# Weighted values in batches of one key half instead of two, with fewer P tiles and separate q/k and output buffers

## What was changed

`weighted_values` takes one key half of a head group at a time: 8 products, issued sixteen slots after the last tile of the half. The first half of a group starts the sums in `Ob`, the second, four slots later, ends them. The semaphore `PV_done` counts these batches, 28 for a sequence where it was 16 for head groups, and the waits on it are rewritten; V is overwritten once the batches before the last 16 are done. The P tiles go from 12 to 8. `qk32` gets a second buffer, so that the waits for its readers look one head group further back. `yc` is a buffer of its own instead of a name for `yb`, and `y_evacuate` no longer waits for the store.

```diff
--- before.py
+++ after.py
@@ -151,11 +151,9 @@
     return tiles_before(t, p) + tile_of(p, 2 * GROUP * hg + 2 * GROUP - 1)[3] + 1
 
 
-def group_of(tile):
-
-    seq, n = divmod(tile, 112)
-    p, n = (0, 2 * n) if n < 16 else (1 + (n - 16) // 32, (n - 16) % 32)
-    return (seq * PER_SEQ + p) * NGROUP + n // (2 * GROUP)
+def batches_before(t, p):
+
+    return t * 7 - (0, 3, 2, 1)[p]
 
 
 def key_chunks(p, qc):
@@ -577,14 +575,14 @@
         xa = sb("xa", [P, TILES, D], F32)
         xs = sb("xs", [P, 2, D], F16)
         xT = sb("xT", [P, 2, KD, STEP], F16)
-        qk32 = sb("qk32", [P, 2, STEP], F32)
+        qk32 = sb("qk32", [P, 2, 2, STEP], F32)
         qkp = sb("qkp", [P, NGROUP, 2, 2, STEP], F16)
 
 
         QK3 = W["QK3"]
         Q3, K3 = QK3[:, :, 0, :], QK3[:, :, 1:, :].rearrange("p h b n -> p h (b n)")
         V = sb("V", [P, SEQ // P, D], F32)
-        NSM, NPT = 3, 12
+        NSM, NPT = 3, 8
         Sm = sb("Sm", [P, NSM, WIN], F32)
         nmax = sb("nmax", [P, 2, TILES * GROUP], F32)
         sums = sb("sums", [P, 2, TILES * GROUP], F32)
@@ -604,7 +602,7 @@
         z_r = sb("z_r", [LR, STEP], F32)
         r32, sq32 = sb("r32", [P, 2, 2 * STEP], F32), sb("sq32", [P, 2, 2 * STEP], F32)
         r2 = sb("r2", [P, 2, KH, STEP], F16)
-        yc = yb
+        yc = sb("yc", [P, TILES, D], F32)
         lnst = sb("lnst", [P, 4, 6], F32)
         lnmv = sb("lnmv", [P, 4, 2], F32)
         lnve = sb("lnve", [P, 4, 1], F32)
@@ -757,23 +755,22 @@
                                    Q3[:, h, q0:q0 + width], start=True, stop=True, skip_group_check=True)
                 mm.then_inc(M["T_full"], 1)
 
-            def weighted_values(t, p, hg):
-                last = tile_of(p, 8 * hg + 2 * GROUP - 1)[3]
-                pe.wait_ge(M["T_masked"], tiles_before(t, p) + last + 1)
-                need(pe, M["OT_lo"], t * NGROUP + hg)
+            def weighted_values(t, p, hg, half):
+                n = tile_of(p, 8 * hg + half * GROUP + GROUP - 1)[3]
+                pe.wait_ge(M["T_masked"], tiles_before(t, p) + n + 1)
+                first = half == 0 or p == 0
+                if first:
+                    need(pe, M["OT_lo"], t * NGROUP + hg)
                 pe.wait_ge(M["A_free"], t * NA + V_POS[1] + 1)
-                now, past = p * TILES, (p - 1) * TILES
-                spans = [(now, 0, 0, STEP, 0), (now + 1, 2, P, P, 0)]
-                if p:
-                    spans = [(past + 1, 1, 0, STEP, GROUP), (past, 0, 0, P, GROUP)] + spans
-                for k, (c, blk, q0, width, back) in enumerate(spans):
+                c0 = (p - 1 + half) * TILES
+                spans = ((c0 + 1, 1, 0, STEP), (c0, 0, 0, P)) if half == 0 else ((c0, 0, 0, STEP), (c0 + 1, 2, P, P))
+                for k, (c, blk, q0, width) in enumerate(spans):
                     for r in range(GROUP):
                         h = hg * GROUP + r
-                        n = tiles_before(t, p) + last - back - GROUP + 1 + r
-                        src = PT[:, n % NPT].rearrange("p b n -> p (b n)")
+                        src = PT[:, (n - GROUP + 1 + r) % NPT].rearrange("p b n -> p (b n)")
                         mm = pe.matmul(Ob[r * HD:(r + 1) * HD, q0:q0 + width], V[:, c, h * HD:(h + 1) * HD],
-                                       src[:, blk * P:blk * P + width], start=(k == 0),
-                                       stop=(k == len(spans) - 1), skip_group_check=True)
+                                       src[:, blk * P:blk * P + width], start=(first and k == 0),
+                                       stop=(half == 1 and k == 1), skip_group_check=True)
                 mm.then_inc(M["PV_done"], 1)
 
             def product3(outp, a, b):
@@ -874,8 +871,8 @@
                     if it.has(0):
                         scores(it.t, it.p, s)
                     ok, t, p, i = lagged(it, s, LAG_PV)
-                    if ok and i % 8 == 7:
-                        weighted_values(t, p, i // 8)
+                    if ok and i % GROUP == GROUP - 1 and tile_of(p, i):
+                        weighted_values(t, p, i // 8, i // GROUP % 2)
                     for t, p, m in due(it, FF1_SLOT, s, 1, -1):
                         hidden_low_rank(t, m)
                     for t, p, (i, half) in due(it, V_SLOT, s, 0, 2):
@@ -923,14 +920,12 @@
             def exponentials_transposed(t, p, i):
                 hg, half, r, n = tile_of(p, i)
                 act.wait_ge(M["T_full"], tiles_before(t, p) + n + 1)
-                tile = tiles_before(t, p) + n
-                if tile >= NPT:
-                    act.wait_ge(M["PV_done"], group_of(tile - NPT) + 1)
-                act.activation(PT[:, tile % NPT].rearrange("p b n -> p (b n)"), Tb[:, 0:WIN], ACT.Exp,
+                need(act, M["PV_done"], batches_before(t, p) + n // GROUP - 1)
+                act.activation(PT[:, n % NPT].rearrange("p b n -> p (b n)"), Tb[:, 0:WIN], ACT.Exp,
                                bias=1.0, scale=c_score).then_inc(M["T_exp"], 1)
 
             def out_hi(t, p, hg):
-                act.wait_ge(M["PV_done"], t * NGROUP + hg + 1)
+                act.wait_ge(M["PV_done"], batches_before(t, p) + (2 * hg + 2 if p else hg + 1))
                 need(act, M["C_full"], (t - 1) * NC + 2)
                 act.activation(OT[:, 0, hg, :], Ob[:, 0:STEP], ACT.Copy).then_inc(M["OT_hi"], 1)
 
@@ -946,11 +941,11 @@
             def qk_bias(t, hg):
                 act.wait_ge(M["A_full"], t * NA + QK_POS[hg] + 1)
 
-                need(act, M["qk_hi_done"], t * NGROUP + hg)
-                need(act, M["qk_lo_done"], t * NGROUP + hg)
-                act.activation(qk32[:, 0], Ab[:, 0:STEP], ACT.Identity, bias=W["bqs"][:, 0, hg:hg + 1],
+                need(act, M["qk_hi_done"], t * NGROUP + hg - 1)
+                need(act, M["qk_lo_done"], t * NGROUP + hg - 1)
+                act.activation(qk32[:, hg % 2, 0], Ab[:, 0:STEP], ACT.Identity, bias=W["bqs"][:, 0, hg:hg + 1],
                                scale=c_q)
-                act.activation(qk32[:, 1], Ab[:, STEP:2 * STEP], ACT.Identity,
+                act.activation(qk32[:, hg % 2, 1], Ab[:, STEP:2 * STEP], ACT.Identity,
                                bias=W["bqs"][:, 1, hg:hg + 1], scale=c_k).then_inc(M["A_free"], 1)
 
             def b_hi(t, i):
@@ -1070,7 +1065,7 @@
 
             def v_evacuate(t, p, i):
                 v.wait_ge(M["A_full"], t * NA + V_POS[i] + 1)
-                need(v, M["PV_done"], (t - 2) * NGROUP)
+                need(v, M["PV_done"], batches_before(t, p) - 16)
                 v.scalar_tensor_tensor(V[:, p * TILES + i, :], Ab[:, :], W["c"][:, 2:3], W["bv"][:],
                                        ALU.mult, ALU.add).then_inc(M["A_free"], 1)
 
@@ -1078,11 +1073,10 @@
                 v.wait_ge(M["A_free"], t * NA + QK_POS[hg] + 1)
 
                 need(v, M[f"stacked{hg}"], t * 3 * GROUP * 16)
-                v.tensor_copy(qkp[:, hg, :, 0], qk32[:]).then_inc(M["qk_hi_done"], 1)
+                v.tensor_copy(qkp[:, hg, :, 0], qk32[:, hg % 2]).then_inc(M["qk_hi_done"], 1)
 
             def y_evacuate(t, i):
                 v.wait_ge(M["C_full"], t * NC + i + 1)
-                need(v, M[f"stored{i}"], (t - 1) * 16)
                 v.scalar_tensor_tensor(yb[:, i], Cb[:, :], W["c"][:, 4:5], W["bo"][:], ALU.mult,
                                        ALU.add).then_inc(M["C_free"], 1)
 
@@ -1237,7 +1231,7 @@
             def mask_tile(t, p, i):
                 hg, half, r, n = tile_of(p, i)
                 settled_wait(g, W["consts"], M["T_exp"], tiles_before(t, p) + n + 1)
-                blk = PT[:, (tiles_before(t, p) + n) % NPT, 0:3:2, :]
+                blk = PT[:, n % NPT, 0:3:2, :]
                 if half == 0:
                     g.affine_select(out=blk, in_=blk, compare_op=ALU.is_gt, fill=zero, base=0,
                                     pattern=[[0, 2], [-1, P]], channel_multiplier=1).then_inc(M["T_masked"], 1)
@@ -1247,7 +1241,7 @@
 
             def qk_lo(t, hg):
                 g.wait_ge(M["qk_hi_done"], t * NGROUP + hg + 1)
-                g.tensor_tensor(qkp[:, hg, :, 1], qk32[:], qkp[:, hg, :, 0],
+                g.tensor_tensor(qkp[:, hg, :, 1], qk32[:, hg % 2], qkp[:, hg, :, 0],
                                 ALU.subtract).then_inc(M["qk_lo_done"], 1)
 
             def first_residual(t, p, i):
```

## The computation

```python
def block(x, ...):                      # x: (8, 1024, 512)
    q, k, v = (heads(layernorm(x) @ Wp.T + bp) for each of q, k, v)
    kw, vw = window_kv(k), window_kv(v)            # previous 256 and current 256
    scores = einsum('bhnqd,bhnkd->bhnqk', qb, kw) * scale
    valid = (t <= s_ + W) & (t >= s_ + 1) & (n * W - W + t >= 0)
    attn = softmax(where(valid, scores, NEG), axis=-1)
    out = einsum('bhnqk,bhnkd->bhnqd', attn, vw) @ Wo.T + bo
    x = x + layernorm(out)
    y = layernorm(x)
    h = bitlinear(y, w_fc) + gate * (y @ v.T @ fast_b.T @ u.T)
    r = maximum(h, 0.0)
    return x + layernorm(bitlinear(r * r, w_proj))
```

## Baseline

| | |
|---|---|
| time, median of 3 runs | 2365.35 us (2364.45 to 2365.74) |
| time of the profiled execution | 2365.35 us |
| its span | 2363.6 us |
| mean granted TensorE clock | 0.975 |
| PE busy | 2200.6 us (93%) |
| DVE busy | 1692.1 us (72%) |
| ACT busy | 1645.2 us (70%) |
| POOL busy | 1362.5 us (58%) |
| share of the products `Ob` in the chain that ended last | 7% |

### One profiled run, no edit

How to read it: one execution, slowest core, us unless ns; L and a number is a source line. 1 busy time by engine, 2 the same in 40 slices (tenths; PEclk the granted TensorE clock), 3 DMA queues, 4 the chain that set the end, 5 groups by cost and what they waited for, 6 DMA issues and landing times.

```text
span 2363.6 us, 60604 instructions
## 1 busy us (share of the span) xinstructions
PE 2200.6 (93%) x20124; PEld 1654.0 (70%) x20124; DVE 1692.1 (72%) x4247; ACT 1645.2 (70%) x4613; POOL 1362.5 (58%) x2473
## 2 busy tenths in 40 slices
PE   3267899999999999999999999999999999999998
PEld 2244677777777777777777777777777777777665
DVE  7535677777777777777767877777777777677754
ACT  4326777677767777677776777677776777777752
POOL 2014566666656666656665666666665666665553
PEclk9588999999999999999999999999999999999999
DMA  6112223322222222222232322222222232222210
GB/s 225 27 45 68 58 65 73 76 70 62 64 70 73 61 67 75 73 65 67 62 71 64 68 73 67 71 69 64 67 63 70 72 72 64 70 65 56 55 31 27
DMA packets 323336, 159.90 MB, mean 68 GB/s; under 512 B 203456, under 2 KB 293568, under 8 KB 322512
## 3 DMA queue, kind: packets, MB, share of 16 engines
q1 hardware_dynamic: 323024, 156.03, 26.4%
HBM read 46.83 MB, written 16.78 MB: 27 GB/s over the span
## 4 chain that ended last, share of the span: by engine, by line
PE 76%; DVE 7%; issue 4%; ACT 3%; SPq 3%; DMA 2%; POOL 0%; DVEq 0%; POOLq 0%; ACTq 0%
PE Ab L784 19%; PE F L839 17%; PE F L866 12%; PE Cb L784 9%; PE Ob L774 7%; PE Tb L756 6%; PE S L742 5%; SPq L693 3%; PE F L851 2%; DVE lnst L1049 1%; DVE QK L1041 1%; DVE yb L1098 1%; ACT Sm L913 1%; DMA x2T<-xs 1%; DVE r L1135 1%
## 5 line engine op out<-in xcount | busy, mean ns | idle before, releaser
L929 ACT ACTIVATE PT<-Tb 128x384 f32<-128x384 f32 x896 | 438.3, 489 | 405.6 <-PE Tb L756 398.6
L913 ACT ACTIVATE Sm<-Sm,nmax 128x384 f32<-128x384 f32 (+2 forms) x1024 | 584.1, 570 | 144.2 <-DVE nmax L1032 140.7
L1032 DVE CUSTOM_DVE_ANT_0 Sm<-S,mask,scales 128x384 f32<-128x384 f32 (+2 forms) x1024 | 571.7, 563 | 132.3 <-PE S L742 121.8
L839 PE MATMUL F<-x2T,t 128*128 128x256 f16 x4096 | 489.0, 272 | 0.0
L866 PE MATMUL F<-t,r 128*128 128x512 f16 x2048 | 484.7, 380 | 0.7 <-DVE r L1135 0.7
L839 PEld LDWEIGHTS F<-x2T,t 128*128 128x128 f16 x4096 | 398.0, 98 | 52.1
L784 PE MATMUL Ab<-xT,w_attn 128*128 128x256 f16 x3072 | 384.5, 276 | 37.3 <-DMA xT<-xs 32.5
L784 PEld LDWEIGHTS Ab<-xT,w_attn 128*128 128x128 f16 x3072 | 295.7, 99 | 92.6 <-issue 45.5
L866 PEld LDWEIGHTS F<-t,r 128*128 128x128 f16 x2048 | 195.5, 98 | 200.4 <-ACT r L979 4.6
L1245 POOL TENSOR_SCALAR_AFFINE_SELECT PT<-PT 128x256 f32<-128x256 f32 x512 | 265.2, 522 | 117.9 <-ACT PT L929 114.3
L742 PE MATMUL S<-QK 96*128 96x384 f16 (+2 forms) x1280 | 315.7, 280 | 9.5 <-DVE nmax L1032 9.5
(11 more groups left out here) (157 smaller groups left out, 3155.6 us busy)
## 6 DMA issues: line engine op xcount, KB each, us to landing
QK<-qkp SPq DMA_DIRECT2D x1536, 32.0 KB, 1.9
xa<-in_x SPq DMA_DIRECT2D x64, 256.0 KB, 2.9
x<-in_x SPq DMA_DIRECT2D x64, 256.0 KB, 2.9
out<-yb SPq DMA_DIRECT2D x64, 256.0 KB, 2.2
stage<-in_w_fc SPq DMA_DIRECT2D x4, 1024.0 KB, 9.6
stage<-in_w_proj SPq DMA_DIRECT2D x4, 1024.0 KB, 5.8
turned<-parts SPq DMA_TRANSPOSE x128, 2.3
stage<-in_Wq SPq DMA_DIRECT2D x1, 1024.0 KB, 5.6
```

Source lines behind the costliest of these rows:

```text
L839: pe.matmul(Fb[b][:, half * STEP:(half + 1) * STEP], W["t1"][:, k, mc * P:(mc + 1) * P], x2T[:, part, k, :], start=(half == 0 and k == 0 a ...
L913: act.activation(blk, blk, ACT.Exp, bias=nmax[:, hg % 2, j % 8:j % 8 + 1], scale=-1.0, accum_out=sums[:, hg % 2, j % 8:j % 8 + 1]).then_in ...
L929: act.activation(PT[:, tile % NPT].rearrange("p b n -> p (b n)"), Tb[:, 0:WIN], ACT.Exp, bias=1.0, scale=c_score).then_inc(M["T_exp"], 1)
L1032: v.tensor_tensor_reduce(Sm[:, j % NSM, c0:WIN], Sb[j % 2][:, c0:WIN], W["mask"][:, c0:WIN], W["c"][:, 3:4], 3e38, ALU.add, ALU.min, nmax[ ...
```

## Timing with the edit

Slower: a run takes 0.61% more time than it did.

| | before | after |
|---|---|---|
| time, median | 2364.9 us (2361.79 to 2365.74) | 2378.85 us (2376.69 to 2380.89) |
| ratio to before, 95% interval | | 1.0061 [1.0044, 1.0079] |
| span of the profiled execution | 2363.6 us | 2376.6 us |
| PE busy | 2200.6 us | 2217.4 us |

A forecast was written before the change was run, and what follows sets the result against it. The prediction took TensorE to bound the kernel in the steady state and summed 2365.35 + 22 (added batches) - 2 (idle time given back) = 2385 us, range 2375 to 2393 us.

The forecast's parts named there:

- What bounds the kernel: Steady state, 300 to 2250 us: TensorE is the bound, busy 1936.41 of 1950.00 us; at most 13.6 us can come back.
- The price of a batch: TensorE's products with V: 96 more batches at 0.23 us each (0.14 us for halving, 0.09 us ahead), 22 us slower.
- What comes back: TensorE's idle time: second qk32 buffer, separate yc and weaker wait for V credited with 2 us.
- Eight P tiles: P tiles, eight instead of twelve: still two slots between the batch freeing a tile and the exponential overwriting it; nothing charged.
- The way to the other side: TensorE's half batches: entry gap and drain hidden, looser waits recover most of 13.6 us; about 2354 us, faster given 0.04.

The follow-up runs named there:

- run 87: Not a run's label: "run" is a verb here; the changed kernel had executed 87 added batches by the low-rank product of step 28.

## Looking back

### Why the time rose, and where the prediction was right or wrong

**What bounds the kernel: right.** TensorE is busy 1936.41 of 1950 us in the steady stretch, at a granted clock of 1.00 before and after. Its stream grew and the kernel with it. The 13.6 us that the prediction took as the most that can come back there are idle time between modelled ends, and idle time understates a wait: one of 0.37 us by the starts shows as 0.21 us.

**The price of a batch: right, and the main cause of the slower kernel.** The change cuts every full batch of products with V in two, which adds 96 batches. The prediction priced one at 0.23 us from the half batches of before (0.79 us each, against 1.44 us for a whole one, and 0.09 us ahead of each): 96 x 0.23 = 22 us. With the batches cut in two pieces inside one slot, and nothing else changed, the kernel took 2385.72 us against 2364.82 us, 20.9 us more; 92 batches were really added there, which at this price is 21 us. With the split alone, without the change's second buffers, it took 2376.3 us against 2378.85 us for the whole change. The price is not a semaphore's: a second piece that waits for nothing still started 0.10 us late behind the product ahead of it. These products use TensorE as four column tiles of 128x32, all others in these steps as 128x128, 96x128 or 128x96. The Trainium skill, in "TensorEngine Tiling (Array Packing)", section "Key Properties", says "Changing tiling mode (not just tile) drains the TensorE". The trace fits this: a batch costs about 0.14 us beyond its share of the products and 0.09 to 0.10 us on entry, wherever it stands. No run here changed the tiling itself, so that it is the mode and not another trait of these fp32 products remains argued.

**What comes back: wrong in cause and in size.** The prediction credited the second `qk32` buffer, the separate `yc` and the weaker wait for V with 2 us. The two buffers are worth nothing measurable: TensorE's wait on `qk32` is 11.6 us before and after, and the kernel without them is as fast. (The wait for V was not tried alone.) What came back is about 8 us net, against the 22 us, and the kernel with the split alone has it too. The larger part of it is one wait. Before, the transposed scores of one head group waited 0.37 us in three of four steps for VectorE's copy of the shift. The chain to that copy takes 10.58 us from an earlier product of TensorE, which had 10.21 us of other work meanwhile. One of the new half batches falls into that gap and puts 0.88 us of work there. Summed from 300 to 2190 us, the delays ahead of such products, beyond the usual 1.73 us from the product before, fell from 8.7 to 2.2 us, so 6.4 us are explained by it.

The chain itself took 10.53 us to the end of the copy before and after. That the work in the gap is the cause, and not the shorter batch ahead of the output product, shows in two runs, and a third fits it. Where the batch was cut but stayed in its slot, and where it was moved behind that slot's product, the gap held the same 10.21 us and the wait stayed (9.0 and 8.5 us in the list of waits, 8.7 us before). Where the whole batch of that head group was moved one slot later, into the gap, the wait fell to 2.9 us and the kernel to 2354.4 us, against 2364.09 us for the one before. This run also moved the two copies of that batch's sums, so it does not isolate the gap.

The rest is read from one execution of each kernel, and no cause of it is shown. At the low-rank product of step 28, the first step of the last sequence, the changed kernel was 16.0 us behind. By then it had run 87 added batches (20.1 us) and half a batch of products that now comes earlier (0.65 us); less the 6.4 us this is 14.3 us, so 1.7 us were lost, in small amounts. At the end of the span it was 13.0 us behind, although nine added batches less that half, 1.4 us, lay between: 4.5 us came back in the last steps. The half batches alone do not explain this: by the same count the kernel with the split alone gained 3.0 us there, and the kernel with one whole batch a slot later, which adds none, 3.1 us. Together 22.2 + 1.7 - 6.4 - 4.5 = 13.0 us, the difference of the spans. The kernel before scatters by more than these last terms, from 2359.67 to 2368.37 us.

**Eight P tiles: right.** Nothing was charged for them, and in neither kernel with eight tiles, the changed one and the one with the split alone, does ScalarE's list of waits show an exponential that waits for products with V. Eight tiles were not tried with whole batches.

**The way to the other side: did not happen.** It assumed that entry and drain are hidden where the half batches fall. Of the half batches between 300 and 2190 us, none took less than 0.79 us, and each stood 0.09 us further behind its scores than an ordinary product does behind the same scores.

So the total of 2385 us was 6 us too high, because the credit for what comes back was 2 us where about 8 us came.

### What to carry to other kernels

When an engine is full, price a split by what one more entry costs, and look for a place in the same trace where the smaller form already runs: two halves less one whole, and the longer gap ahead of one of them, are the price. Then look at what the moved piece will stand between. A piece of work on the full engine covers the latency of a chain on the others, and by moving it without adding any, one place cost 15 us (a bank that was no longer covered while ScalarE emptied it) and another gained 10 us. In a timeline, compare the time that the chain takes between two products of the full engine with the work that the engine has between them; the difference is the wait, or the room. Other chains lie close behind: with the whole batch a slot later the wait did not vanish, but fell to 0.09 us, set by a chain from the next product.

### What the runs showed of the hardware

A batch of products in 128x32 tiles between products in larger ones costs 0.10 us on entry even where it waits for no semaphore: 1.41 us from the start of twelve products ahead to it, against 1.31 us to an ordinary one. TensorE's busy time does not show it: the ends of products are modelled, and the list of waits shows 0.21 us where the starts are 0.37 us late. Differences of starts were the better measure throughout.
